# Third layer-1 rest product loaded ahead of the next quarter and used last, and a tile's gathers ended two slabs sooner, in a recommendation tower on one core

## The chip, the cores and the metric

The kernel runs on one NeuronCore of a Trainium2 chip. The metric is the device time of one execution in microseconds (us); lower is better. Nothing is shared with another core. The engines that matter are TensorE (PE, matrix products), VectorE (DVE), ScalarE (ACT), GpSimd (POOL, which also issues DMAs of its own), and SyncE (SP), which here only issues DMAs. "SPq" in a row is SP's queue issuing a DMA.

## The reference, cut to what matters

2048 samples. Each takes one row of 16 numbers out of each of 39 tables; `e` is then (sample, field, dim). Two layers of a compressed interaction network follow, and a small tower on their sums.

```
x1[b,s,d] = relu(sum_{h,m} e[b,h,d] * e[b,m,d] * W1[s,h,m] + b1[s])     # s = 0..127
x2[b,s,d] = relu(sum_{h,m} x1[b,h,d] * e[b,m,d] * W2[s,h,m] + b2[s])    # s = 0..127
z = concat(sum_d x1, sum_d x2)                                          # 256 per sample
h = relu(concat(z, dense) @ W_top1 + b); h = relu(h @ W_top2 + b); y = h @ W_top3
```

## The kernel before, in words

**Tiles, quarters, slabs, groups.** A tile `t` is 128 samples (16 tiles). Its 16 dims fall into four quarters `q` of four slabs `d`; a slab is one dim of 128 samples. Layer 2 goes slab by slab: for each of 10 groups `g` of four fields (the last has three) TensorE makes `parts` = x1 times W2 in three products of high and low halves (lines 1212 to 1214) into one of five banks of PSUM, so it can be at most five groups ahead of whoever empties them. ScalarE scales the parts of six groups by the field (line 778), VectorE scales and adds those of groups 1, 3, 6 and 9 (line 1067). GpSimd adds one half of ScalarE's lanes to the other by DMA (`add_halves`, line 600, then `add_more`, line 607), and VectorE folds what is left (`fold`, lines 943 to 955).

**Layer 1** is made a quarter ahead in the gaps of that loop. The 780 pairs of fields are laid out as six chunks of up to 128 products and a rest of 18 pairs. For a chunk, `one` and `other` are loaded (`spread_fields`) from a copy of the tile's fields in DRAM, `spread_from`; VectorE multiplies them (`make_pairs`, line 890); of the chunks 2 to 5 ScalarE and VectorE make high and low parts; TensorE adds each to `x1_sum` (`use_pairs`). The rest is made once a tile for all four quarters: `rest_pairs` and `rest_other` are loaded (`spread_rest`, lines 373 and 375, eight DMAs, called by `load_rest`), VectorE multiplies them (`make_rest`, line 904), ScalarE and VectorE split the product (`make_rest_high` 683, `make_rest_low` 913), and `copy_rest` brings 32 rows of a quarter into `rest` by three DMAs (lines 504 to 506). When the last product of a quarter is in, ScalarE takes `x1_high` from `x1_sum` (`keep_x1`, line 691) and VectorE `x1_low` and the running sum (`split_x1`, lines 922 and 927 or 932).

**Gathers.** GpSimd issues 39 indirect DMAs per tile into `rows` (line 571), some in each slab behind that slab's `add_halves` and `add_more`: of tile t + 2 fields 0 to 23 in the slabs 7 to 15 of tile t, and the other 15 in the slabs 0 to 5 of the tile after. ScalarE then copies `rows` to `fields` (`copy_fields`, line 743) at `FIELDS_AT`, quarter 1, slab 2, group 4; TensorE turns them, ScalarE keeps them (`KEEP_AT`, quarter 1, slab 3, group 4), and SP writes them to `spread_from` (`write_fields`, line 433) and reads them back as said.

**The order of the work is written out by hand.** Tables name the slab and group after which a step stands in an engine's program: in `PAIRS_AT`, `USE_AT`, `HIGH_AT`, `LOW_AT` the key is (slab, group) and the value (quarters ahead, chunk); `CHUNKS` means the rest. `REST_AT`, `REST_HIGH_AT`, `REST_LOW_AT` are (quarter, slab, group); `FIRST_...` hold in the first tile. An engine runs its program in order, so a step that waits holds everything behind it on that engine. The tiles 1 to 14 are a loop on the device, the tiles 0 and 15 are written out around it.

SP's order in the loop, before:

```
spread_fields(t + 1, 0); load_rest(t + 1); spread_fields(t + 1, 1)
copy_rest(t + 1, 0); copy_rest(t + 1, 1); spread_fields(t + 1, 2); copy_rest(t + 1, 2)
```

Of the kernel before, what the change touches and what calls it, by code (L numbers as in the profile page):

```python
# [7 lines left out]
DIM = 16  # L8
# [7 lines left out]
P = 128  # L16
TILES = BATCH // P
QUARTERS = 4
# [56 lines left out]
KEEP_AT = (1, 3, 4)  # L75
LATER_AT = (3, 4)
SOONER_AT = (3, 4)
USE_ORDER = [0, 1, 2, 3, CHUNKS, 4, 5]
PAIRS_AT = {(2, 1): (2, 0), (0, 1): (1, 1), (0, 3): (1, 2), (0, 6): (1, 3), (1, 1): (1, 4), (1, 3): (1, 5)}
USE_AT = {(3, 7): (2, 0), (0, 6): (1, 1), (1, 4): (1, 2), (1, 6): (1, 3), (1, 8): (1, CHUNKS),  # L80
          (2, 2): (1, 4), (2, 5): (1, 5)}
HIGH_AT = {(0, 7): (1, 2), (1, 0): (1, 3), (1, 5): (1, 4), (1, 7): (1, 5)}
LOW_AT = {(0, 9): (1, 2), (1, 1): (1, 3), (1, 6): (1, 4), (1, 9): (1, 5)}
REST_AT = (2, 2, 9)
REST_HIGH_AT = (2, 3, 4)
REST_LOW_AT = (2, 3, 9)
FIRST_REST_AT = (2, 3, 6)
FIRST_REST_HIGH_AT = (3, 0, 0)
FIRST_REST_LOW_AT = (3, 0, 3)
# [5 lines left out]
                (2, 4): (1, CHUNKS)}  # L95
FIRST_HIGH_AT = {(0, 5): (1, 2), (0, 8): (1, 3), (1, 2): (1, 4), (1, 5): (1, 5)}
FIRST_LOW_AT = {(0, 9): (1, 2), (1, 1): (1, 3), (1, 3): (1, 4), (1, 6): (1, 5)}
X1_AT = (2, 7)
SPLIT_AT = (2, 9)
FOLD_AT = {(0, 6): [1], (1, 6): [2], (2, 3): [3], (2, 6): [4], (3, 1): [5], (3, 3): [6], (3, 6): [7, 0]}  # L100
P1_AT = (0, 9)
P2_AT = (0, 3, 9)
AHEAD = 3
# [10 lines left out]


GATHER_SLAB = 7
EARLY_SLABS = 6
LATE_TABLES = 24
FIRST_TABLES = 20
BLOCK_FIELDS = P // DIM  # L120


# [41 lines left out]
def dlrm_tower(nc, dense_t, ids, tables, w1_a, w1_b, w1_rest_a, w1_rest_b, w2_t, b2, wt1, bt1, wt2, bt2, wt3, spread_from, out):  # L164
# [11 lines left out]
    with ctx:  # L176
# [3 lines left out]
        def sem(name):  # L180
            return ctx.enter_context(nc.semaphore(name))
# [160 lines left out]
        wt1_dense_loaded = sem("wt1_dense_loaded")  # L342

        USES = CHUNKS + 1
        REST_LOADS = 16 * 2 * QUARTERS
        REST_COPIES = 16 * 3
        TOP_LOADS = 6

# [19 lines left out]
        def spread_rest(eng):  # L368

            row = DIM * P  # L370
            for q in range(QUARTERS):
                rows_of = slice(REST * q, REST * q + REST_PAIRS)
                eng.dma_start(rest_pairs[rows_of, :],  # L373
                              from_dram(q, 1, [3 * row, 2], [2 * row, REST_HALF])).then_inc(rest_spread, 16)
                eng.dma_start(rest_other[rows_of, :],  # L375
                              from_dram(q, REST_PARTNER, [0, 2], [2 * row, REST_HALF])).then_inc(rest_spread, 16)

        def spread_other(eng, q, j):

# [13 lines left out]
        def _(sp):  # L393
# [101 lines left out]
            def copy_rest(t, q, begun=False):  # L495

                if not begun:
                    quarter = t * QUARTERS + q
                    sp.wait_ge(rest_low_made, t + 1)
                    sp.sem_inc(spread_begun)  # L500
                    sp.wait_ge(pairs_used, quarter * USES - 2 * USES + place(CHUNKS))
                    sp.sem_inc(spread_begun)
                of = slice(REST * q, REST * (q + 1))
# [7 lines left out]
            sp.wait_ge(ones_made, 2)  # L511
            spread_fields(0, 0, nth=0)
            spread_rest(sp)
            spread_fields(0, 1, nth=1)
# [3 lines left out]
            spread_fields(0, 2, nth=2)  # L518
# [5 lines left out]
            write_fields(1)  # L524
            spread_fields(1, 0)
            load_rest(1)
            spread_fields(1, 1)
            copy_rest(1, 0)
            copy_rest(1, 1)
# [3 lines left out]
            def tile(t, last=False):  # L533
                spread_fields(t, 3)
                copy_rest(t, 3)
                if last:

                    sp.wait_ge(rest_made, TILES)
                    sp.dma_start(wt1_dense, wt1[2 * P:2 * P + DENSE, :]).then_inc(wt1_dense_loaded, 16)
                else:  # L540
                    wait_spread_read(t)
                    write_fields(t + 1)
                    spread_fields(t + 1, 0)
                    load_rest(t + 1)
# [102 lines left out]
        def _(act):  # L647
# [54 lines left out]
            act.wait_ge(ones_made, 2)  # L702
# [5 lines left out]
            spread_other(act, 0, 0)  # L708
            for c in SPLIT:
                make_pairs_high(c, 0, nth=0)  # L710
            make_rest_high(0, first=True)
            keep_x1(0, 0, nth=0)

            def make_top_high(name, piece):

# [153 lines left out]
        def _(dve):  # L869
# [165 lines left out]
            make_pairs_low(5, 0)  # L1035
            make_pairs(0, 0, 0, nth=0)
            make_pairs(0, 0, 1, nth=0)
            make_rest(0)
            make_rest_low(0, first=True)
            dve.wait_ge(top_loaded, 16 * TOP_LOADS)  # L1040
            split_x1(0, 0, 0, nth=0)

            def tile(t, first=False, last=False):
                dve.wait_ge(act_fields_copied, t * 2 + 1)
# [73 lines left out]
        def _(pe):  # L1118
# [25 lines left out]
            def use_pairs(c, t, q, nth=None):  # L1144

                quarter = t * QUARTERS + q

                begins = c == (USE_ORDER if nth is None else HEAD_ORDER)[0]
                ends = nth is None and c == USE_ORDER[-1]
                if c == CHUNKS and nth == 0:  # L1150

                    pe.wait_ge(rest_made, 1)
                    nc.tensor.matmul(x1_sum[:], w1_rest_whole[:], rest_pairs[0:REST, :],
                                     start=False, stop=True).then_inc(pairs_used, 1)
                    return
                if c == CHUNKS:

                    pe.wait_ge(rest_copied[q % 2], t * (2 * REST_COPIES) + (q + 1) // 2 * REST_COPIES)
                    nc.tensor.matmul(x1_sum[:], w1_rest[:], rest[:, q % 2, :],
                                     start=False, stop=nth is not None).then_inc(pairs_used, 1)  # L1160
                    return
                if begins and nth != 0:
                    pe.wait_ge(x1_low_kept, quarter)
                    pe.wait_ge(p1_summed, quarter)
                k = chunk_size(c)
                if c in SPLIT:

                    s = SPLIT.index(c)
                    pe.wait_ge(pairs_low_made, quarter * NS + (s + 1))
                    low = pairs_low[0:k, s, :]  # L1170
                    nc.tensor.matmul(x1_sum[:], w1_high[0:k, s, :], pairs_high[0:k, s, :], start=begins, stop=False)  # L1171
                    nc.tensor.matmul(x1_sum[:], w1_low[0:k, s, :], pairs_high[0:k, s, :], start=False, stop=False)
                    nc.tensor.matmul(x1_sum[:], w1_high[0:k, s, :], low, start=False, stop=ends).then_inc(pairs_used, 1)  # L1173
# [211 lines left out]
```

## Time and profile before

| | us |
|---|---|
| median of three runs | 2493.28 (2488.12 to 2509.22) |
| the profiled execution | 2504.86 |
| its span, first to last instruction | 2502.9 |
| PE busy | 2189.9 (87%) |
| DVE busy | 1945.5 (78%) |
| ACT busy | 1892.6 (76%) |
| POOL busy | 1214.2 (49%) |

The profile is of one execution. Starts and lengths are in us; an idle time stands in brackets with what ended it. A slab is named by quarter, slab and group in the text, as (2,2,9). The mean clock granted to TensorE was 0.945 of full speed.

### The profile page before, as it was taken

To read this page: it belongs to the slowest core of one execution; us is meant where nothing else is said; L and a number is where in the kernel's file an instruction comes from. 1 tells how busy PE (TensorE), PEld (TensorE's weight loads), DVE (VectorE), ACT (ScalarE), POOL (GpSimd) and SP (SyncE) were. 2 spreads that over 40 slices of the span, in tenths; PEclk is the share of its full clock that TensorE was granted. 3 is DMA by queue.
4 is the path that set the end of the run, shared out by engine and by line. 5 is a ranking of instruction groups with operands and counts; after the bars stand their busy time and mean duration, and the time that the engine had idled before them with its cause. 6 is when DMAs were issued, how large, how long until landed. Compare 5 with 4: busy or idle time off the path is not lost.

```text
span 2502.9 us, 45164 instructions
## 1 busy us (share of the span) xinstructions
PE 2189.9 (87%) x9089; PEld 1741.8 (70%) x9089; DVE 1945.5 (78%) x5261; ACT 1892.6 (76%) x6628; POOL 1214.2 (49%) x1183
## 2 busy tenths in 40 slices
PE   0889989897998989979897997989899898998998
PEld 0677767676776767767676776767677676776776
DVE  1779878786887878778786887878788787877793
ACT  1778878786787778868786887778788777887794
POOL 7645454454545545444553555545454554544120
PEclk9999999899999989989998999999999999998999
DMA  3788787788778778767887878778778867877670
GB/s 102 161 170 170 159 168 147 160 175 165 145 160 171 153 162 178 157 144 155 170 170 154 169 155 171 139 166 176 161 158 159 184 139 165 178 157 147 135 147 17
DMA packets 173261, 389.31 MB, mean 156 GB/s; under 512 B 32066, under 2 KB 57474, under 8 KB 172882
## 3 DMA queue, kind: packets, MB, share of 16 engines
q0 software_dynamic: 94464, 273.82, 60.7%
q1 hardware_dynamic: 78160, 112.92, 15.2%
q14 instruction: 187, 1.52, 0.2%
q10 hardware_dynamic: 434, 0.79, 0.1%
q8 instruction: 16, 0.26, 0.0%
HBM read 98.91 MB, written 7.35 MB: 42 GB/s over the span
## 4 chain that ended last, share of the span: by engine, by line
PE 53%; DMA 16%; SPq 10%; issue 8%; DVE 5%; ACT 4%; POOL 3%; DVEq 1%; ACTq 0%; POOLq 0%
PE parts L1212 15%; PE parts L1214 14%; PE parts L1213 14%; DMA rest_other<-spread_from 11%; PE x_sum L1176 3%; DVE lanes L1067 3%; POOL rows L571 3%; ACT scaled L778 2%; DMA rows<-tbl,idx 2%; SPq L373 2%; SPq L375 2%; SPq L380 2%; DMA spread_from<-fields_t 2%; PE x_sum L1171 1%; PE x_sum L1173 1%
## 5 line engine op out<-in xcount | busy, mean ns | idle before, releaser
L1212 PE MATMUL parts<-w_high,x_high 128*128 128x512 f32 (+1 forms) x2560 | 1080.0, 422 | 237.7 <-DVE lanes L1067 175.0
L1067 DVE SCALAR_TENSOR_TENSOR lanes<-parts,act_fields,lanes 128x128 f32<-128x128 f32 x3328 | 949.7, 342 | 159.0 <-PE parts L1214 144.4
L778 ACT ACTIVATE scaled<-parts,act_fields 128x128 f32<-128x128 f32 x3072 | 880.6, 400 | 197.9 <-PE parts L1214 189.5
L1213 PE MATMUL parts<-w_low,x_high 128*128 128x512 f32 (+1 forms) x2560 | 1010.5, 395 | 2.8 <-issue 2.8
L1214 PE MATMUL parts<-w_high,x_low 128*128 128x512 f32 (+1 forms) x2560 | 1010.9, 395 | 0.0
L778 ACT ACTIVATE lanes<-parts,act_fields 128x128 f32<-128x128 f32 x3072 | 868.1, 416 | 126.7 <-PE parts L1214 110.5
L571 POOL DMA_INDIRECT rows<-tbl,idx x648 | 729.2, 1125 | 196.4 <-issue 190.1
L1212 PEld LDWEIGHTS parts<-w_high,x_high 128*128 128x128 f32 x2560 | 497.0, 194 | 386.5 <-DVE lanes L1067 199.6
L600 POOL DMA_DIRECT2D lanes<-scaled x256 | 246.5, 963 | 906.4 <-ACT scaled L778 878.5
L1213 PEld LDWEIGHTS parts<-w_low,x_high 128*128 128x128 f32 x2560 | 497.1, 194 | 125.3 <-issue 34.9
L1214 PEld LDWEIGHTS parts<-w_high,x_low 128*128 128x128 f32 x2560 | 494.9, 193 | 104.2 <-issue 3.0
L607 POOL DMA_DIRECT2D lanes<-lanes x256 | 285.6, 1116 | 125.1 <-DMA lanes<-scaled 106.5
L890 DVE TENSOR_TENSOR pairs<-one,other 128x512 f32<-128x512 f32 x384 | 261.1, 680 | 6.8 <-DMA one<-spread_from 6.8
L943 DVE TENSOR_TENSOR folded<-lanes 128x640 f32<-128x640 f32 x256 | 209.6, 819 | 35.9 <-DMA lanes<-lanes 20.7
L674 ACT ACTIVATE pairs_high<-pairs 128x512 fp32r<-128x512 f32 x256 | 178.6, 698 | 16.6 <-DVE pairs L890 16.6
L897 DVE TENSOR_TENSOR pairs_low<-pairs,pairs_high 128x512 fp32r<-128x512 f32 x256 | 174.6, 682 | 3.4 <-ACT pairs_high L674 3.1
L948 DVE TENSOR_TENSOR folded<-folded 128x512 f32<-128x512 f32 (+1 forms) x192 | 164.8, 858 | 0.1
L1176 PE MATMUL x_sum<-pairs,w 128*128 128x512 f32 x256 | 146.5, 657 | 0.0
L1067 DVE SCALAR_TENSOR_TENSOR lanes<-parts,act_fields,b_rows 128x128 f32<-128x128 f32 x256 | 88.2, 345 | 67.6 <-issue 48.8
L1171 PE MATMUL x_sum<-pairs_high,w_high 128*128 128x512 f32 x256 | 101.2, 395 | 14.0 <-DVE pairs_low L897 14.0
L904 DVE TENSOR_TENSOR rest_pairs<-rest_pairs,rest_other 128x512 f32<-128x512 f32 x16 | 11.1, 692 | 130.1 <-DMA rest_other<-spread_from 130.1
L1173 PE MATMUL x_sum<-pairs_low,w_high 128*128 128x512 f32 x256 | 100.7, 393 | 0.0
(118 smaller groups left out, 947.2 us busy)
## 6 DMA issues: line engine op xcount, KB each, us to landing
lanes<-scaled POOLq DMA_DIRECT2D x256, 768.0 KB, 6.1
lanes<-lanes POOLq DMA_DIRECT2D x256, 256.0 KB, 7.9
other<-spread_from SPq DMA_DIRECT2D x189, 234.0 KB
one<-spread_from SPq DMA_DIRECT2D x128, 234.0 KB
rows<-tbl,idx POOLq DMA_INDIRECT x648, 2.3
rest<-rest_high SPq DMA_DIRECT2D x126, 64.0 KB, 6.8
other<-spread_from SPq DMA_DIRECT2D x63, 66.0 KB
rest<-rest_low SPq DMA_DIRECT2D x63, 64.0 KB, 7.8
```

Of the source, the lines that this page charges most:

```text
L571: nc.gpsimd.indirect_dma_start(out=rows[:, f, :], out_offset=None, in_=tables[f], in_offset=bass.IndirectOffsetOnAxis(ap=rows_of[:, f:f + ...
L600: nc.gpsimd.dma_start(lanes[:, d, 0:HALF], scaled[:, d % 2, :], accum_op=ALU.add).then_inc(halves_added[d], 16)
L607: nc.gpsimd.dma_start(lanes[:, d, HALF - MORE:HALF], lanes[:, d, 0:MORE], accum_op=ALU.add).then_inc(more_added[d], 16)
L674: nc.scalar.activation(pairs_high[0:n, SPLIT.index(c), :], pairs[0:n, c, :], ACT.Copy).then_inc(pairs_high_made, 1)
L778: last_one = nc.scalar.activation(into, parts[:, g % BANKS, S2 * j:S2 * (j + 1)], ACT.Copy, scale=act_fields[:, m, i:i + 1])
L890: nc.vector.tensor_tensor(out=pairs[0:k, c, :], in0=one[0:k, q % 2, i, :], in1=other[0:k, q % 2, j, :], op=ALU.mult).then_inc(pairs_made, 1)
L943: nc.vector.tensor_tensor(out=folded[:, d, :], in0=lanes[:, d, MORE:MORE + FOLDED * S2], in1=lanes[:, d, MORE + FOLDED * S2:LANES * S2], o ...
L1067: nc.vector.scalar_tensor_tensor(out=into, in0=part, scalar=scale, in1=into if made else b2_rows[:], op0=ALU.mult, op1=ALU.add).then_inc(t ...
L1176: nc.tensor.matmul(x1_sum[:], w1[0:k, c, :], pairs[0:k, c, :], start=begins, stop=False).then_inc(pairs_used, 1)
L1212: nc.tensor.matmul(into, high, w2_high[:, w], start=True, stop=False)
L1213: nc.tensor.matmul(into, high, w2_low[:, w], start=False, stop=False)
L1214: nc.tensor.matmul(into, low, w2_high[:, w], start=False, stop=True).then_inc(parts_made, 1)
```

## The change

1. The rest's loads are four instead of eight: each run of nine pairs is loaded for all four quarters at once, 36 rows a DMA, so the rows of a quarter lie four apart and `copy_rest` takes every fourth row. The bytes are the same.
2. `load_rest(t + 1)` stands in front of `spread_fields(t + 1, 0)` on SP, no longer behind it.
3. `make_rest` moves from (2,2,9) to (2,3,3), `make_rest_high` from (2,3,4) to (2,3,7), `make_rest_low` from (2,3,9) to (3,0,1).
4. The rest is used last: TensorE's use moves from (1,8) to (2,7); `keep_x1` from (2,7) to (2,8), `split_x1` from (2,9) to (3,1). Around it on VectorE the product of chunk 0 two quarters ahead moves from (2,1) to (2,9) and fold 5 from (3,1) to (2,9).
5. Gathers: 27 instead of 24 in the slabs 7 to 15, the other 12 in the slabs 0 to 3 (`EARLY_SLABS` 4); in the first tile 24 instead of 20 stand ahead of the loop and 15 in four slabs.
6. For the very first quarter the rest is loaded, multiplied and used by itself (`spread_first_rest`, two DMAs), and the tile's whole rest comes behind `split_x1`; SP's first orders are changed to fit.

```
-USE_ORDER = [0, 1, 2, 3, CHUNKS, 4, 5]
-PAIRS_AT = {(2, 1): (2, 0), (0, 1): (1, 1), (0, 3): (1, 2), (0, 6): (1, 3), (1, 1): (1, 4), (1, 3): (1, 5)}
+USE_ORDER = [0, 1, 2, 3, 4, 5, CHUNKS]
+PAIRS_AT = {(2, 9): (2, 0), (0, 1): (1, 1), (0, 3): (1, 2), (0, 6): (1, 3), (1, 1): (1, 4), (1, 3): (1, 5)}
-          (2, 2): (1, 4), (2, 5): (1, 5)}                # USE_AT, with (1, 8): (1, CHUNKS) before
+          (2, 5): (1, 5), (2, 7): (1, CHUNKS)}
-REST_AT = (2, 2, 9); REST_HIGH_AT = (2, 3, 4); REST_LOW_AT = (2, 3, 9)
+REST_AT = (2, 3, 3); REST_HIGH_AT = (2, 3, 7); REST_LOW_AT = (3, 0, 1)
-X1_AT = (2, 7); SPLIT_AT = (2, 9);  FOLD_AT ... (3, 1): [5]
+X1_AT = (2, 8); SPLIT_AT = (3, 1);  FOLD_AT ... (2, 9): [5]
-EARLY_SLABS = 6; LATE_TABLES = 24; FIRST_TABLES = 20
+EARLY_SLABS = 4; LATE_TABLES = 27; FIRST_TABLES = 24
...
         def spread_rest(eng):
             row = DIM * P
-            for q in range(QUARTERS):
-                rows_of = slice(REST * q, REST * q + REST_PAIRS)
+            half = QUARTERS * REST_HALF
+            for run, (_, _, field, partner, _, by) in enumerate(REST_RUNS):
+                rows_of = slice(half * run, half * (run + 1))
                 eng.dma_start(rest_pairs[rows_of, :],
-                              from_dram(q, 1, [3 * row, 2], [2 * row, REST_HALF])).then_inc(rest_spread, 16)
+                              from_dram(0, field, [by * row, REST_HALF], [QCOLS, QUARTERS])).then_inc(rest_spread, 16)
                 eng.dma_start(rest_other[rows_of, :],
-                              from_dram(q, REST_PARTNER, [0, 2], [2 * row, REST_HALF])).then_inc(rest_spread, 16)
+                              from_dram(0, partner, [by * row, REST_HALF], [QCOLS, QUARTERS])).then_inc(rest_spread, 16)
+        def spread_first_rest(eng):
+            eng.dma_start(first_pairs[0:REST_PAIRS, :],
+                          from_dram(0, 1, [3 * row, 2], [2 * row, REST_HALF])).then_inc(first_rest_spread, 16)
+            eng.dma_start(first_other[0:REST_PAIRS, :],
+                          from_dram(0, REST_PARTNER, [0, 2], [2 * row, REST_HALF])).then_inc(first_rest_spread, 16)
...
                     write_fields(t + 1)
+                    load_rest(t + 1)
                     spread_fields(t + 1, 0)
-                    load_rest(t + 1)
                     spread_fields(t + 1, 1)
...
             make_pairs(0, 0, 1, nth=0)
+            dve.wait_ge(first_rest_spread, 2 * 16)
+            nc.vector.tensor_tensor(out=first_pairs, in0=first_pairs, in1=first_other,
+                                    op=ALU.mult).then_inc(first_rest_made, 1)
+            dve.wait_ge(top_loaded, 16 * TOP_LOADS)
+            split_x1(0, 0, 0, nth=0)
             make_rest(0)
             make_rest_low(0, first=True)
-            dve.wait_ge(top_loaded, 16 * TOP_LOADS)
-            split_x1(0, 0, 0, nth=0)
```

## Rows read from the trace of the kernel before

**Rows 1.** The page: busy time of each engine.

```profile
PE 2189.9 (87%) x9089; PEld 1741.8 (70%) x9089; DVE 1945.5 (78%) x5261; ACT 1892.6 (76%) x6628; POOL 1214.2 (49%) x1183
```

**Rows 2.** Waits over the whole span: total us, times, longest.

```profile
DVE rest_pairs L904 <- DMA rest_other<-spread_from: 130.1, 16, 11.2
...
ACT fields L743 <- DMA rows<-tbl,idx: 72.2, 15, 5.2
...
DVE x_low L922 <- ACT x_high L691: 63.4, 16, 4.6
...
DVE lanes L1067 <- issue: 56.1, 15, 5.5
...
DVE folded L943 <- DMA lanes<-lanes: 20.7, 14, 4.3
```

**Rows 3.** VectorE in order of time; first rest product, loop starts of two tiles.

```profile
74.55 0.69 DVE L904 TENSOR_TENSOR rest_pairs<-rest_pairs,rest_other 128x512 f32<-128x512 f32 x1 [2.16 <-DMA rest_other<-spread_from]
...
370.73 0.35 DVE L1067 SCALAR_TENSOR_TENSOR lanes<-parts,act_fields,b_rows 128x128 f32<-128x128 f32 x1 [4.32 <-issue]
...
2153.55 0.35 DVE L1067 SCALAR_TENSOR_TENSOR lanes<-parts,act_fields,b_rows 128x128 f32<-128x128 f32 x1 [4.41 <-issue]
```

**Rows 4.** VectorE in order of time, one tile of the loop.

```profile
1265.07 0.35 DVE L1067 SCALAR_TENSOR_TENSOR lanes<-parts,act_fields,b_rows 128x128 f32<-128x128 f32 x1 [4.11 <-issue]
...
1287.53 0.68 DVE L922 SCALAR_TENSOR_TENSOR x_low<-x_sum,x_high 128x512 fp32r<-128x512 f32 x1
...
1323.26 0.69 DVE L922 SCALAR_TENSOR_TENSOR x_low<-x_sum,x_high 128x512 fp32r<-128x512 f32 x1 [4.17 <-ACT x_high L691]
...
1356.75 0.68 DVE L922 SCALAR_TENSOR_TENSOR x_low<-x_sum,x_high 128x512 fp32r<-128x512 f32 x1
...
1368.40 0.69 DVE L904 TENSOR_TENSOR rest_pairs<-rest_pairs,rest_other 128x512 f32<-128x512 f32 x1 [10.38 <-DMA rest_other<-spread_from]
...
1400.63 0.68 DVE L922 SCALAR_TENSOR_TENSOR x_low<-x_sum,x_high 128x512 fp32r<-128x512 f32 x1
```

**Rows 5.** TensorE in order of time, the same tile.

```profile
1321.66 0.50 PE L1212 MATMUL parts<-w_high,x_high 128*128 128x512 f32 x1 [3.85 <-ACT scaled L778]
...
1370.18 0.80 PE L1212 MATMUL parts<-w_high,x_high 128*128 128x512 f32 x1 [10.52 <-DVE lanes L1067]
```

**Rows 6.** Stretches: us, busy time by engine (PE, PEld, DVE, ACT, POOL), granted clock, DMA share, GB/s.

```profile
1322.00:1326.00 4.00, 4.00 (x15) 3.22 (x14) 2.74 (x7) 3.92 (x15) 1.25 (x3) 0.57 0.00 0
1326.00:1356.00 30.00, 30.00 (x133) 24.40 (x132) 26.07 (x72) 26.09 (x94) 14.44 (x16) 1.00 0.97 202
1363.00:1374.00 11.00, 3.81 (x9) 2.67 (x9) 5.59 (x16) 2.86 (x10) 0.00 (x0) 0.53 0.40 96
...
1265.00:1413.00 148.00, 130.50 (x553) 104.92 (x553) 119.51 (x327) 115.60 (x410) 75.38 (x73) 0.95 0.80 163
2302.00:2440.00 138.00, 131.03 (x545) 103.87 (x544) 117.62 (x323) 116.33 (x411) 30.97 (x36) 0.95 0.73 139
```

**Rows 7.** SP's queue in order of time, the same tile.

```profile
1334.68 0.91 SPq L465 DMA_DIRECT2D one<-spread_from  x1
...
1342.61 0.66 SPq L373 DMA_DIRECT2D rest_pairs<-spread_from  x1
...
1348.47 0.69 SPq L375 DMA_DIRECT2D rest_other<-spread_from  x1
```

**Rows 8.** GpSimd in order of time: last gather of a tile; a slab with three gathers, start to start.

```profile
1316.51 0.94 POOL L571 DMA_INDIRECT rows<-tbl,idx  x1 [0.30 <-issue]
...
2291.84 0.98 POOL L600 DMA_DIRECT2D lanes<-scaled  x1 [3.68 <-ACT scaled L778]
...
2300.63 1.01 POOL L600 DMA_DIRECT2D lanes<-scaled  x1
```

**Rows 9.** The gathers and the copies of the rest by themselves: ns min/median/max; us to landing.

```profile
L571 POOL DMA_INDIRECT rows<-tbl,idx x648: 940/1065/2023, 3.1 to 2305.5; - x162
...
DMA to landing us min/median/max: 2.0/7.2/11.7
```

More of the change, by code:

```diff
@@ L77 @@
 SOONER_AT = (3, 4)
-USE_ORDER = [0, 1, 2, 3, CHUNKS, 4, 5]
-PAIRS_AT = {(2, 1): (2, 0), (0, 1): (1, 1), (0, 3): (1, 2), (0, 6): (1, 3), (1, 1): (1, 4), (1, 3): (1, 5)}
-USE_AT = {(3, 7): (2, 0), (0, 6): (1, 1), (1, 4): (1, 2), (1, 6): (1, 3), (1, 8): (1, CHUNKS),
-          (2, 2): (1, 4), (2, 5): (1, 5)}
+USE_ORDER = [0, 1, 2, 3, 4, 5, CHUNKS]
+PAIRS_AT = {(2, 9): (2, 0), (0, 1): (1, 1), (0, 3): (1, 2), (0, 6): (1, 3), (1, 1): (1, 4), (1, 3): (1, 5)}
+USE_AT = {(3, 7): (2, 0), (0, 6): (1, 1), (1, 4): (1, 2), (1, 6): (1, 3), (2, 2): (1, 4),
+          (2, 5): (1, 5), (2, 7): (1, CHUNKS)}
 HIGH_AT = {(0, 7): (1, 2), (1, 0): (1, 3), (1, 5): (1, 4), (1, 7): (1, 5)}
 LOW_AT = {(0, 9): (1, 2), (1, 1): (1, 3), (1, 6): (1, 4), (1, 9): (1, 5)}
-REST_AT = (2, 2, 9)
-REST_HIGH_AT = (2, 3, 4)
-REST_LOW_AT = (2, 3, 9)
+REST_AT = (2, 3, 3)
+REST_HIGH_AT = (2, 3, 7)
+REST_LOW_AT = (3, 0, 1)
 FIRST_REST_AT = (2, 3, 6)
@@ L97 @@
 FIRST_LOW_AT = {(0, 9): (1, 2), (1, 1): (1, 3), (1, 3): (1, 4), (1, 6): (1, 5)}
-X1_AT = (2, 7)
-SPLIT_AT = (2, 9)
-FOLD_AT = {(0, 6): [1], (1, 6): [2], (2, 3): [3], (2, 6): [4], (3, 1): [5], (3, 3): [6], (3, 6): [7, 0]}
+X1_AT = (2, 8)
+SPLIT_AT = (3, 1)
+FOLD_AT = {(0, 6): [1], (1, 6): [2], (2, 3): [3], (2, 6): [4], (2, 9): [5], (3, 3): [6], (3, 6): [7, 0]}
 P1_AT = (0, 9)
@@ L116 @@
 GATHER_SLAB = 7
-EARLY_SLABS = 6
-LATE_TABLES = 24
-FIRST_TABLES = 20
+EARLY_SLABS = 4
+LATE_TABLES = 27
+FIRST_TABLES = 24
 BLOCK_FIELDS = P // DIM
@@ L222, in dlrm_tower @@
         ident = sb("ident", [P, P])
+        first_pairs = folded[0:REST, 0, 0:QCOLS]
+        first_other = folded[0:REST, 1, 0:QCOLS]
         wt1_dense = rest_other[0:DENSE, :]
@@ L299, in dlrm_tower @@
         rest_spread = sem("rest_spread")
+        first_rest_spread = sem("first_rest_spread")
+        first_rest_made = sem("first_rest_made")
         pairs_made = sem("pairs_made")
@@ L344, in dlrm_tower @@
         USES = CHUNKS + 1
-        REST_LOADS = 16 * 2 * QUARTERS
+        REST_LOADS = 16 * 4
         REST_COPIES = 16 * 3
@@ L370, in spread_rest @@
             row = DIM * P
-            for q in range(QUARTERS):
-                rows_of = slice(REST * q, REST * q + REST_PAIRS)
+            half = QUARTERS * REST_HALF
+            for run, (_, _, field, partner, _, by) in enumerate(REST_RUNS):
+                rows_of = slice(half * run, half * (run + 1))
                 eng.dma_start(rest_pairs[rows_of, :],
-                              from_dram(q, 1, [3 * row, 2], [2 * row, REST_HALF])).then_inc(rest_spread, 16)
+                              from_dram(0, field, [by * row, REST_HALF], [QCOLS, QUARTERS])).then_inc(rest_spread, 16)
                 eng.dma_start(rest_other[rows_of, :],
-                              from_dram(q, REST_PARTNER, [0, 2], [2 * row, REST_HALF])).then_inc(rest_spread, 16)
+                              from_dram(0, partner, [by * row, REST_HALF], [QCOLS, QUARTERS])).then_inc(rest_spread, 16)
+        def spread_first_rest(eng):
+            row = DIM * P
+            eng.dma_start(first_pairs[0:REST_PAIRS, :],
+                          from_dram(0, 1, [3 * row, 2], [2 * row, REST_HALF])).then_inc(first_rest_spread, 16)
+            eng.dma_start(first_other[0:REST_PAIRS, :],
+                          from_dram(0, REST_PARTNER, [0, 2], [2 * row, REST_HALF])).then_inc(first_rest_spread, 16)
         def spread_other(eng, q, j):
@@ L502, in copy_rest @@
                     sp.sem_inc(spread_begun)
-                of = slice(REST * q, REST * (q + 1))
+                of = slice(q, P, QUARTERS)
                 sp.dma_start(rest_bits[0:REST, q % 2, :], rest_high_bits[of, :]).then_inc(rest_copied[q % 2], 16)
@@ L510, in _ @@
             sp.wait_ge(fields_out, 16 * OUT_DMAS)
-            sp.wait_ge(ones_made, 2)
+            sp.wait_ge(ones_made, 4)
             spread_fields(0, 0, nth=0)
+            spread_first_rest(sp)
+            spread_fields(0, 1, nth=1)
             spread_rest(sp)
-            spread_fields(0, 1, nth=1)
+            spread_fields(0, 2, nth=2)
             sp.wait_ge(rest_low_made, 1)
@@ L517, in _ @@
             copy_rest(0, 2, begun=True)
-            spread_fields(0, 2, nth=2)
             spread_fields(0, 3)
@@ L524, in _ @@
             write_fields(1)
+            load_rest(1)
             spread_fields(1, 0)
-            load_rest(1)
             spread_fields(1, 1)
@@ L701, in _ @@
             keep_first_fields_t()
-            act.wait_ge(ones_made, 2)
             act.wait_ge(first_out, 16 * (BLOCKS_T - 2))
@@ L710, in _ @@
                 make_pairs_high(c, 0, nth=0)
+            keep_x1(0, 0, nth=0)
             make_rest_high(0, first=True)
-            keep_x1(0, 0, nth=0)
             def make_top_high(name, piece):
@@ L1006, in keep_h1_low @@
                                             op=ALU.subtract).then_inc(h1_low_kept, 1)
+            nc.vector.memset(first_pairs, 1.0).then_inc(ones_made, 1)
+            nc.vector.memset(first_other, 1.0).then_inc(ones_made, 1)
             nc.vector.memset(rest_pairs[:], 1.0).then_inc(ones_made, 1)
@@ L1148, in use_pairs @@
                 begins = c == (USE_ORDER if nth is None else HEAD_ORDER)[0]
-                ends = nth is None and c == USE_ORDER[-1]
                 if c == CHUNKS and nth == 0:
-                    pe.wait_ge(rest_made, 1)
-                    nc.tensor.matmul(x1_sum[:], w1_rest_whole[:], rest_pairs[0:REST, :],
+                    pe.wait_ge(first_rest_made, 1)
+                    nc.tensor.matmul(x1_sum[:], w1_rest_whole[:], first_pairs,
                                      start=False, stop=True).then_inc(pairs_used, 1)
@@ L1159, in use_pairs @@
                     nc.tensor.matmul(x1_sum[:], w1_rest[:], rest[:, q % 2, :],
-                                     start=False, stop=nth is not None).then_inc(pairs_used, 1)
+                                     start=False, stop=True).then_inc(pairs_used, 1)
                     return
@@ L1172, in use_pairs @@
                     nc.tensor.matmul(x1_sum[:], w1_low[0:k, s, :], pairs_high[0:k, s, :], start=False, stop=False)
-                    nc.tensor.matmul(x1_sum[:], w1_high[0:k, s, :], low, start=False, stop=ends).then_inc(pairs_used, 1)
+                    nc.tensor.matmul(x1_sum[:], w1_high[0:k, s, :], low, start=False, stop=False).then_inc(pairs_used, 1)
                     return
```

## The prediction

> **What bounds the kernel now.** I read the page first: TensorE is busy for 2189.9 of 2502.9 us, the next two engines for under 80% [rows 1]. So TensorE's work is the floor, and what can be won is the 313 us in which it stands. Then the list of waits, to see who holds it: VectorE waits 130.1 us for the loads of the rest, ScalarE 72.2 us for the gathers, VectorE 63.4 us for ScalarE's `x1_high` and 56.1 us for "issue" [rows 2]. The counts, 15 or 16, say that each comes about once a tile. Then one tile in order of time, to see whether these holes reach TensorE:
>
> - (1,2,4), `copy_fields`: ScalarE waits 72.2 / 15 = 4.8 us for the last gather [rows 2], which GpSimd issues only at 1316.51 [rows 8]. `keep_x1` is queued behind it, so VectorE waits 4.17 us in front of `x1_low` [rows 4], and TensorE, its five banks full, 3.85 us [rows 5].
> - (2,2,9), `make_rest`: VectorE waits 10.38 us in this tile [rows 4], TensorE 10.52 us [rows 5]. Over the loop it is (130.1 - 2.16) / 15 = 8.5 us.
> - The turn of VectorE's loop: 4.11 us of "issue" at 1265.07 [rows 4].
>
> After each hole TensorE's granted clock is at the lower level for a while: 0.57 of full speed in 1322 to 1326 and 0.53 in 1363 to 1374, against 1.00 in 1326 to 1356, when it ran without a gap [rows 6]. So a hole costs more than its length.
>
> **The pace without holes.** From the loop starts of two tiles twelve apart, a tile takes (2153.55 - 370.73) / 12 = 148.6 us [rows 3]. The four `x1_low` cut it into quarters [rows 4]. From the first to the second are 35.73 us, less the hole of 4.17: 31.6. From the second to the third 33.49, in which VectorE has no hole but TensorE comes out of one at the low clock and does the five turns besides. From the third to the fourth 43.88, less 10.38: 33.5, again with the low clock. I take 31.6 for a quarter (7.9 for a slab), 0.9 for the turns (an estimate: four products' time at 30 us for 133 [rows 6]), and leave the loop's turn at 4.1: 4 x 31.6 + 0.9 + 4.1 = 131.4 us. A check: the last tile has neither gathers nor the rest's wait, but has the top's pieces and fresh code, and takes about 138 us [rows 6].
>
> **The change part by part.**
>
> *Gathers.* The same 39 per tile; the last leaves GpSimd behind slab 3 rather than slab 5. ScalarE asks in slab 6, and two slabs are 2 x 7.9 = 15.8 us against a wait of 4.8. The wait goes, with `x1_low`'s behind it. Worth 4.17 us and the low clock that follows: 33.49 - 31.6 - 0.9 = 1.0, so 5.2 us a tile. What is paid for it is that thirteen slabs in a row have three gathers, where some had two; three slabs have none.
>
> *Rest.* Before, its eight loads start at 1342.61, are issued by 1349.16, and are in at 1368.40, 19.2 us after the last issue [rows 4, 7]. Copies of the rest, 64 KB each, land in 7.2 us in the median and 11.7 at most [rows 9]. Now the loads start where `spread_fields(t + 1, 0)` did, 1334.68, and four issues at about 0.7 us each end at 1337.6 [rows 7]. With the landing between 2.0 (the shortest of the copies) and 19.2 us they are in between 1339.6 and 1356.8. I take 8 us, near the copies', as 36 rows of 2 KB are 72 KB against their 64. VectorE asks at (2,3,3): before at 1358.0 (1368.40 - 10.38), now eight of its terms, a fold and `x1_low`'s place in the order further on, about 3 us, less the 2 us or so by which the stretch in front gets shorter: about 1359. Even at the worst landing it does not wait. Worth 8.5 us and the low clock, 33.5 - 31.6 = 1.9: 10.4 us a tile.
>
> The Trainium skill, "DMA: Bandwidth & Descriptors", the section "Why a DMA increments its semaphore by 16 and not by 1", says that a DMA runs on as many engines, 16 at most, as divide the slowest dimension of both of its patterns. By that rule the old loads (18 rows from 2 runs) ran on 2 engines and the new ones (36 from 9) run on 9; the slow landing of 19.2 us agrees, and the new loads would be near the short end. The sum above holds without it.
>
> What the loads are moved past on SP: `spread_fields(t + 1, 0)`, whose eight loads start 3 us later. Their first reader, chunk 0 two quarters ahead, moves from (2,1) to (2,9), some 6 us later, so nothing is lost. `spread_fields(t + 1, 1)` starts 3 us sooner, as four issues are gone. The first `copy_rest` waits for `make_rest_low`, now at (3,0,1); its use is at (3,2,7), more than two slabs or 16 us on, against a landing of 11.7 at most [rows 9].
>
> *Order at the quarter's end.* `x1_sum` is closed at (2,7) instead of (2,5). ScalarE reads it at (2,8), VectorE at (3,1), and TensorE needs it empty at (3,7). Behind VectorE's group 1 stand `x1_low` and the running sum, 0.68 us each [rows 4], before it is empty; TensorE has groups 6 and 7 to do from the moment group 1's bank is free, six products or 1.35 us at the pace above. So between 0 and about 0.5 us a quarter; I take 0.2, 0.8 a tile. VectorE's own work is the same.
>
> *The start.* The first rest product no longer waits 2.16 us [rows 3], but the tile's whole rest now stands between `split_x1` and the loop: three operations in a chain, some 2 us at 0.69 each [rows 3], and perhaps a load. From -2 to +4 us; I take +1. The two new memsets lie under the load of the weights, at the very start.
>
> *The loop's turn.* VectorE's code ahead of its loop grows by a few instructions. Nothing in the trace says whether 4.1 us depends on that: from 0 to 8.2; I take no change.
>
> **Sum.** 148.6 - 131.4 = 17.2 us a tile at best; the pieces give 5.2 + 10.4 = 15.6, and the rest of the 17.2 is what TensorE loses after the loop's turn, which stays. So 15.6 x 15 = 234. The first tile's waits are of the same kind. Against it: 0.8 x 15 = 12 at the quarters' ends; 1 at the start; and what DMAs and GpSimd give back. DMA engines are busy 0.80 of 148 us, 118 us [rows 6], which in 133 us is 0.89. In the 30 us at 0.97 TensorE never stood [rows 6], so I expect only the folds' wait for `add_more`, 20.7 us in all [rows 2], to double: 20. The profiled run: 2504.86 - 234 + 12 + 1 + 20 = 2304. It lay 11.6 above the median; 2493.28 - 201 = **2292 us**.
>
> **The rivals.**
>
> *A. GpSimd becomes the bound.* A slab with three gathers took 2300.63 - 2291.84 = 8.79 us from one `add_halves` to the next at its longest, most of it without idle time, against 7.9 for TensorE's [rows 8]. If all thirteen slabs ran so: 13 x 8.79 + 3 x 7.9 = 138 us a tile, a saving of 10.6 x 15 = 159: 2334 us. Against it: in that very slab GpSimd first waited 3.68 us for ScalarE [rows 8], outside the 8.79, so it had room behind it. Single gathers took 0.94 to 2.02 us [rows 9]. The Trainium skill, "SBUF — State Buffer", the section "SBUF: two separate sides", warns that GpSimd cannot write descriptors while VectorE runs an instruction of a two-port mode; the spread of the gathers' times would fit it, and more gathers per slab meet it more often.
>
> *B. The rest's wait stays.* If what makes the landing slow is the burst of loads in quarter 2 and not these eight, a landing of over 21 us would be needed to make VectorE wait again. With the whole wait left only the gathers' 5.2 x 15 = 78 is won: 2415 us. Against it: the copies in the same queue land in 11.7 at most [rows 9].
>
> *C. The loop's turn moves.* Fourteen turns at 0 or 8.2 us: 2292 -/+ 57, 2235 or 2349.
>
> *D. Slower than before, by GpSimd.* The mechanism of A further on: `add_halves` is issued late, ScalarE waits for its buffer `scaled`, TensorE for ScalarE. Equal to before is a tile of 148.6 us, (148.6 - 3 x 7.9) / 13 = 9.6 us for each of the thirteen slabs; from there it is slower. At 10 us, 153.7 a tile, it would be 2493 + 5.1 x 15 = 2570. It needs every such slab to be 0.8 us longer than the longest that I found.
>
> *E. Nothing gained:* both waits replaced by another of their length, for instance the loads of quarter t + 1, 0 late. They now start 3 us later for a reader that comes 6 us later, so this speaks against itself: 2480 to 2500.
>
> **Chances.** The forecast 0.64, A 0.16, C 0.08 (half each way), B 0.05, D 0.03, E 0.04. The forecast's own width is from 2250 (nothing given back, 2493 - 234 = 2259, and some of TensorE's loss at the turn besides) to 2330. For eight in ten I go to A and both ends of C, and a part of the way to B: **2236 to 2375**. A measurement of this kernel tells about 1% from no change. Faster by over 1%: 0.93; within 1%: 0.04; slower: 0.03.
>
> **What would show it.** Right: `make_rest` without idle time before it; `copy_fields` and `x1_low` too; tiles of 132 to 135 us; a mean clock near 0.98; DMA share in the loop 0.87 to 0.9; GpSimd's wait for ScalarE, in the slabs with three gathers, smaller but there. Wrong: GpSimd without idle time in slabs 7 to 15 and ScalarE waiting for DMA `lanes<-scaled` (A, D); "DMA rest_other" still above 2 us a tile (B); "issue" before VectorE's first term far from 4.1 us (C); TensorE's `x_sum` products waiting for VectorE at (3,7) or for the copies at (2,7), which I priced at 0.2 and at nothing.

## The result, and the profile after

The changed kernel takes 2250.84 us in the median of four runs (2244.26 to 2257.92), against 2492.44 for the kernel before: a ratio of 0.902, 95% interval 0.8969 to 0.9071. The profiled execution took 2244.26 us, its span 2242.3, against 2504.86 and 2502.9.

The page of the changed kernel, the busy time and the chain that ended last:

```profile
PE 2121.5 (95%) x9089; PEld 1688.5 (75%) x9089; DVE 1932.4 (86%) x5264; ACT 1886.4 (84%) x6628; POOL 1223.2 (55%) x1186
...
PE 80%; DVE 6%; issue 6%; DMA 3%; ACT 2%; POOL 2%; DVEq 1%; SPq 0%; ACTq 0%; POOLq 0%
```

TensorE stands for 121 us where it stood for 313 [rows 1]. That is 192 of the 260.6 us by which the spans differ; the other 68 are TensorE's own busy time, 2189.9 before and 2121.5 now, with the same 9089 matmuls: the mean clock granted to it was 0.945 before and is 0.992 now.

Its waits over the span (total us, times, longest), beside [rows 2]:

```profile
POOL lanes L614 <- ACT scaled L791: 569.0, 159, 13.6
...
DVE lanes L1085 <- issue: 33.8, 10, 3.8
PE parts L1229 <- DVE lanes L1085: 33.2, 13, 3.2
...
DVE folded L956 <- DMA lanes<-lanes: 7.3, 4, 4.3
```

The rows of the rest's loads, of the gathers and of `x1_high` in the loop are gone. What is left in the loop is its turn, the way from VectorE's last instruction of one pass to the first of the next. TensorE's longest other wait, 51.8 us in all for the first tile's fields, lies ahead of the loop. VectorE in order of time, starts of two tiles thirteen apart (the last is tile 15, written out behind the loop), and between them one tile, beside [rows 3, 4]:

```profile
339.62 0.35 DVE L1085 SCALAR_TENSOR_TENSOR lanes<-parts,act_fields,b_rows 128x128 f32<-128x128 f32 x1 [2.46 <-PE parts L1231]
...
1256.43 0.35 DVE L1085 SCALAR_TENSOR_TENSOR lanes<-parts,act_fields,b_rows 128x128 f32<-128x128 f32 x1 [2.89 <-issue]
...
1280.88 0.68 DVE L935 SCALAR_TENSOR_TENSOR x_low<-x_sum,x_high 128x512 fp32r<-128x512 f32 x1
...
1312.37 0.68 DVE L935 SCALAR_TENSOR_TENSOR x_low<-x_sum,x_high 128x512 fp32r<-128x512 f32 x1
...
1344.44 0.68 DVE L935 SCALAR_TENSOR_TENSOR x_low<-x_sum,x_high 128x512 fp32r<-128x512 f32 x1
...
1346.67 0.68 DVE L917 TENSOR_TENSOR rest_pairs<-rest_pairs,rest_other 128x512 f32<-128x512 f32 x1
...
1376.75 0.68 DVE L935 SCALAR_TENSOR_TENSOR x_low<-x_sum,x_high 128x512 fp32r<-128x512 f32 x1
...
2039.50 0.35 DVE L1085 SCALAR_TENSOR_TENSOR lanes<-parts,act_fields,b_rows 128x128 f32<-128x128 f32 x1 [3.07 <-PE parts L1231]
```

A tile takes (2039.50 - 339.62) / 13 = 130.8 us, before 148.6. The quarters between the `x_low` are 31.5, 32.1 and 32.3 us, and neither `x_low` nor the rest's product has an idle time in brackets. SP's queue and GpSimd in the same tile, beside [rows 7] and [rows 8]:

```profile
1320.23 0.85 SPq L378 DMA_DIRECT2D rest_pairs<-spread_from  x1
...
1324.11 1.22 SPq L380 DMA_DIRECT2D rest_other<-spread_from  x1
```

```profile
1287.76 1.01 POOL L614 DMA_DIRECT2D lanes<-scaled  x1
...
1295.84 1.02 POOL L614 DMA_DIRECT2D lanes<-scaled  x1
```

The loads are issued by 1325.3, 21 us before VectorE asks. GpSimd has slabs, as this one of 8.08 us with three gathers, in which it comes to the next `add_halves` without idle time: 48 of 208 between 339 and 2039 us, at most three in a row (before 24 of 184, at most two). Over that tile and over the thirteen, columns as in [rows 6]:

```profile
1256.00:1387.00 131.00, 127.40 (x553) 102.42 (x553) 118.51 (x327) 116.22 (x415) 75.52 (x73) 1.00 0.89 182
...
339.00:2039.00 1700.00, 1662.46 (x7177) 1332.36 (x7178) 1541.47 (x4238) 1496.27 (x5325) 976.22 (x935) 1.00 0.89 183
```

So over thirteen tiles TensorE stands for 37.5 us, 2.9 us a tile.

### The profile page after: what moved, and what is told of

Its sections match the earlier page's. It is cut to its first block, busy times and chain, and to the rows that moved or that the text cites. A ratio compares the mean times of both kernels' runs of the same rounds, so it can differ in the third digit from the quotient of the medians.

```text
span 2242.3 us, 45094 instructions
## 1 busy us (share of the span) xinstructions
PE 2121.5 (95%) x9089; PEld 1688.5 (75%) x9089; DVE 1932.4 (86%) x5264; ACT 1886.4 (84%) x6628; POOL 1223.2 (55%) x1186
## 3 DMA queue, kind: packets, MB, share of 16 engines
q14 instruction: 186, 1.52, 0.2%
## 4 chain that ended last, share of the span: by engine, by line
PE 80%; DVE 6%; issue 6%; DMA 3%; ACT 2%; POOL 2%; DVEq 1%; SPq 0%; ACTq 0%; POOLq 0%
PE parts L1229 22%; PE parts L1231 22%; PE parts L1230 22%; PE x_sum L1193 4%; DVE lanes L1085 3%; PE x_sum L1188 3%; PE x_sum L1189 3%; PE x_sum L1190 3%; DMA lanes<-scaled 2%; POOL rows L585 2%; ACT scaled L791 1%; DVE folded L961 1%; PE x_sum L1176 0%; DVE relu_sum L968 0%; DVE pairs L903 0%
## 5 line engine op out<-in xcount | busy, mean ns | idle before, releaser
L1229 PE MATMUL parts<-w_high,x_high 128*128 128x512 f32 (+1 forms) x2560 | 1050.5, 410 | 39.0 <-DVE lanes L1085 33.2
L1230 PE MATMUL parts<-w_low,x_high 128*128 128x512 f32 (+1 forms) x2560 | 989.7, 387 | 3.5 <-issue 3.5
L1231 PE MATMUL parts<-w_high,x_low 128*128 128x512 f32 (+1 forms) x2560 | 991.1, 387 | 0.0
L585 POOL DMA_INDIRECT rows<-tbl,idx x651 | 742.1, 1140 | 198.4 <-issue 195.5
L1229 PEld LDWEIGHTS parts<-w_high,x_high 128*128 128x128 f32 x2560 | 483.2, 189 | 175.7 <-DVE lanes L1085 54.0
L1230 PEld LDWEIGHTS parts<-w_low,x_high 128*128 128x128 f32 x2560 | 483.2, 189 | 118.9 <-issue 31.6
L1231 PEld LDWEIGHTS parts<-w_high,x_low 128*128 128x128 f32 x2560 | 482.2, 188 | 102.1 <-issue 3.7
L621 POOL DMA_DIRECT2D lanes<-lanes x256 | 280.0, 1094 | 162.1 <-DMA lanes<-scaled 146.5
L1193 PE MATMUL x_sum<-pairs,w 128*128 128x512 f32 x256 | 135.1, 610 | 5.1 <-DVE pairs L903 5.1
L1189 PE MATMUL x_sum<-pairs_high,w_low 128*128 128x512 f32 x256 | 100.8, 394 | 0.0
```

Source lines behind the costliest of these rows:

```text
L585: nc.gpsimd.indirect_dma_start(out=rows[:, f, :], out_offset=None, in_=tables[f], in_offset=bass.IndirectOffsetOnAxis(ap=rows_of[:, f:f + ...
L621: nc.gpsimd.dma_start(lanes[:, d, HALF - MORE:HALF], lanes[:, d, 0:MORE], accum_op=ALU.add).then_inc(more_added[d], 16)
L1229: nc.tensor.matmul(into, high, w2_high[:, w], start=True, stop=False)
L1230: nc.tensor.matmul(into, high, w2_low[:, w], start=False, stop=False)
L1231: nc.tensor.matmul(into, low, w2_high[:, w], start=False, stop=True).then_inc(parts_made, 1)
```

## The experiments

Each ratio is to the kernel before, timed in turns on the same chip, with its 95% interval. The median of before was between 2492 and 2507 us from one comparison to the next, so ratios are compared and not medians; 0.01 is 25 us.

**1. The changed kernel with the gathers as before.**

```
-EARLY_SLABS = 4; LATE_TABLES = 27; FIRST_TABLES = 24
+EARLY_SLABS = 6; LATE_TABLES = 24; FIRST_TABLES = 20
```

> The changed kernel with the gathers as before: 24 tables in the slabs 7 to 15, 15 in the slabs 0 to 5, 20 ahead of the first tile. My theory, that the two waits add up: the wait of the copy of the fields comes back at about 4.8 us a tile, and with it about 5.2 us a tile of time, so 2251 + 78 = about 2329 us. Rival, that the low clock after a hole is what costs, and that in the changed kernel a hole costs more because nothing else is late: up to 8 us a tile, 2370. Rival, that the wait is mostly hidden in the changed kernel since VectorE asks for the first-layer sum later, at slab 3 group 1: under 2 us a tile, 2280 or less.

2332.03 us, ratio 0.9313 (0.9281 to 0.9345). The wait is back, 76.0 us in 15 times against 72.2, and TensorE stands for ScalarE as long as in the kernel before (61.0 us in 19 times there):

```profile
ACT fields L756 <- DMA rows<-tbl,idx: 76.0, 15, 5.4
...
PE parts L1229 <- ACT scaled L791: 61.7, 20, 4.2
```

In the changed kernel the gathers are worth 0.9313 - 0.902 = 0.029 of the time, 73 us; forecast 78. That `x1_low` is asked for later hides next to nothing of it.

**2. The kernel before with the new gathers alone.**

> The kernel before with only the gathers changed (27, 12 in four slabs, 24 in the first tile). If the two waits add up: the wait of the copy of the fields is gone, the wait for the rest's loads stays near 8.5 us a tile, 2492 - 78 = about 2414 us. If the one takes the other's place, since VectorE reaches the rest's product sooner while its loads are not sooner: the wait for the rest grows to 11 us or more, and the time is 2450 or above.

2410.14 us, ratio 0.9611 (0.9575 to 0.9647): 0.039, 97 us. The row of the fields is gone, the rest's wait is

```profile
DVE rest_pairs L904 <- DMA rest_other<-spread_from: 145.4, 16, 11.4
```

against 130.1 [rows 2], so 1 us a tile of one wait turned into the other. It did not take its place. With experiment 1 the savings of the two parts are 0.039 and 0.069, together 0.108 against the measured 0.098: they add up but for a tenth. The gathers are worth 97 us alone and 73 on top of the rest.

**3. The kernel before with only the shape of the rest's loads changed** (with the separate load for the first quarter; the SP order, the place of the product, the order of use and the gathers put back). The edit is against the changed kernel and cut; the order of use is put back as in experiment 8.

```
-                    load_rest(t + 1); spread_fields(t + 1, 0)
+                    spread_fields(t + 1, 0); load_rest(t + 1)
...
-REST_AT = (2, 3, 3); REST_HIGH_AT = (2, 3, 7); REST_LOW_AT = (3, 0, 1)
+REST_AT = (2, 2, 9); REST_HIGH_AT = (2, 3, 4); REST_LOW_AT = (2, 3, 9)
```

> The kernel before with only the shape of the rest's loads changed, four of 72 KB instead of eight of 36 KB a tile (and the separate load for the very first quarter); place on SP, place of the product, the order of use and the gathers as before. Theory of the few engines: the old loads are slow because they run on few DMA engines, so the new ones land within some 8 us of their last issue at about 1346 of the old trace, before VectorE asks at 1358: the wait is gone by the shape alone, 2492 - 156 = about 2336 us. Theory of the burst: the loads are slow because of all that is in flight in that quarter; only three microseconds of issue are won, the wait is 5 us a tile, about 2440 us.

2346.57 us, ratio 0.9358 (0.9322 to 0.9394). The list of waits has no row of the rest any more. The shape alone wins 0.064 where the whole of the rest's part wins 0.069, and their intervals overlap.

**4. The changed kernel with the loads behind the next quarter's again.**

> The changed kernel with the rest's loads behind those of the next quarter again, all else as changed. Theory of the few engines: with the new shape they land within 8 us, the product is asked for at slab 3, no wait, 2251 us, same within 1%. Theory of the place: the wait comes back in part, 3 to 6 us a tile, 2300 to 2340 us.

2256.62 us, ratio 0.901 (0.8981 to 0.9039), the same as the changed kernel. With the new shape the place on SP is worth nothing that can be measured, though a trace of it is seen: VectorE's folds wait for `add_more`

```profile
DVE folded L956 <- DMA lanes<-lanes: 38.9, 16, 4.2
```

where it was 7.3 us, two microseconds a tile more. Part of it is met at the turn of the loop, whose idle time is 2.4 us there on average against 3.2. That a wait of VectorE of this length costs nothing measurable will matter below.

**5. The kernel before with two dimensions swapped.** The decisive one (edit cut): eight loads of 36 KB in the old place, but nine pairs outside and two runs inside, and the weights' rows to match.

```
-REST_RUNS = [(0, 1, 1, REST_PARTNER, REST_HALF, 2), (REST_HALF, 1, 4, REST_PARTNER, REST_HALF, 2)]
+REST_RUNS = [(0, 2, 1, REST_PARTNER, REST_HALF, 2), (1, 2, 4, REST_PARTNER, REST_HALF, 2)]
-      from_dram(q, 1, [3 * row, 2], [2 * row, REST_HALF])
+      from_dram(q, 1, [2 * row, REST_HALF], [3 * row, 2])
-      from_dram(q, REST_PARTNER, [0, 2], [2 * row, REST_HALF])
+      from_dram(q, REST_PARTNER, [2 * row, REST_HALF], [0, 2])
```

> The kernel before, with the two outer dimensions of each of the rest's eight loads swapped (nine pairs outside, two runs inside) and the rows of the weights laid out to match: the same eight DMAs of the same 36 KB in the same place. Theory of the few engines: the loads ran on two of the DMA engines, as two was the outermost size in DRAM, and now run on nine; they land as the four did in the shape experiment, the wait of VectorE is gone or under 1.5 us a tile, 2492 less 130 to 160, about 2350 us. Theory of the burst or of the number of DMAs: nothing changes, 8.5 us of wait a tile, about 2492 us.

2341.24 us, ratio 0.9364 (0.9315 to 0.9413). The rest's product, sixteen times, with nothing that it waited for:

```profile
L904 DVE TENSOR_TENSOR rest_pairs<-rest_pairs,rest_other x16: 677/679/681, 72.6 to 2100.9; 128x512 f32<-128x512 f32 x16
its engine sat idle before it (us, times) until:
who waited for it (us, times):
  ACT rest_high L683: 2.6, 1
```

SP's queue, the last of a tile's eight loads:

```profile
1263.77 0.73 SPq L375 DMA_DIRECT2D rest_other<-spread_from  x1
```

The product of that tile started at 1272.23, also without idle time. Neither the number of DMAs, nor their bytes, nor their place was changed. The 8.5 us a tile were a matter of the order of two dimensions. The Trainium skill, "DMA: Bandwidth & Descriptors", the section "Why a DMA increments its semaphore by 16 and not by 1", has a rule that would explain it: the outermost sizes of both patterns set the number of DMA engines, so two before and nine with the swap. The trace agrees in the landing, 19.2 us before and 7.7 at most now. It does not show which engine moved which packet, and no run gives these loads an outermost size other than 2 and 9, so the mechanism is argued and only the effect of the order is shown.

**6. The changed kernel with eight loads in the old shape, in the new place.**

> The changed kernel with the rest loaded by eight DMAs in the old shape, in the new place on SP and read in the new place. My recorded sum: even at the old landing of 19.2 us behind the last issue (about 3 us later than with four) VectorE does not wait, 2251 to 2265 us. Rival: the slow loads also hold what stands behind them on the same DMA engines, so that the next quarter's chunks come late or the wait at the rest comes back with 2 to 6 us a tile: 2280 to 2340 us.

2279.78 us, ratio 0.913 (0.908 to 0.918): 0.011 or 27 us slower than the changed kernel. The product itself waits only in the first tile. But the next quarter's products and the folds now wait:

```profile
DVE folded L955 <- DMA lanes<-lanes: 26.6, 16, 4.2
...
DVE pairs L902 <- DMA other<-spread_from: 12.3, 13, 1.6
```

The rival was right in kind, and its range began where the time lies: slow loads in front hold what comes behind them. Against experiment 2, which has the same slow loads in the old place, the new place with the later reader and the new order (and the first quarter's own load) still wins 0.9611 - 0.913 = 0.048: it cures the rest's own wait and leaves a part of the price.

**7. All 39 gathers in the slabs 7 to 15.** `LATE_TABLES = 39`, 4.33 a slab.

> The changed kernel with all 39 gathers of a tile in the slabs 7 to 15 (4.33 a slab instead of 3), none in the slabs 0 to 6. The rival of the prediction in which GpSimd becomes the bound: a slab with four gathers takes GpSimd about 8.8 + 1.4 = 10.2 us at its longest and 8.5 us when its own waits are short, against TensorE's 7.9, so nine slabs cost 0.6 to 2 us each: 5 to 18 us a tile, 2330 to 2520 us. If there is slack in the issue of the halves (ScalarE needs them only two slabs later) and the seven free slabs catch up: under 2 us a tile, 2250 to 2280 us.

2297.28 us, ratio 0.919 (0.914 to 0.924): 0.017 or 42 us slower, 2.8 us a tile, below my 5 to 18 and above the 2 of the slack. The way is the one that was named: halves issued late,

```profile
DVE folded L956 <- DMA lanes<-lanes: 67.9, 32, 4.5
ACT scaled L791 <- DMA lanes<-scaled: 58.7, 33, 5.7
```

against 7.3 and 7.8 us in the changed kernel. The halves did not take longer to land, 7.1 us in the median against 9.4, so it is their issue that is late. So with 4.33 gathers a slab GpSimd issues the halves too late. That the seven free slabs make good the rest of the delay is my reading, not shown by a run.

**8. The changed kernel with the old order of use.** `USE_ORDER`, `PAIRS_AT`, `USE_AT`, `X1_AT`, `SPLIT_AT` and `FOLD_AT` as before.

> The changed kernel with the order of layer 1 as before: the rest used in slab 1, x1_high at slab 2 group 7, x1_low at slab 2 group 9, chunk 0 two quarters ahead at slab 2 group 1, fold 5 at slab 3 group 1. My recorded price of the new order is 0.8 us a tile, so undoing it gives 2251 - 12 = about 2239 us, within 0.6% of the changed kernel. Rival: the new order is worth something by itself, since ScalarE no longer waits for the last product and the copies have longer: 2265 us or more.

2241.76 us in six runs, ratio 0.8944 (0.8899 to 0.8989) against 0.902 (0.8969 to 0.9071). The intervals overlap: 0.008 or 19 us less by the ratios, 9 by the medians, on either side of the recorded 12 and in its direction, not settled. The recorded rival, that the new order is worth something by itself (2265 us or more), is refuted.

**9 to 12. The turn of VectorE's loop.** Pairs of a wait that is already met and a semaphore count are put in front of VectorE's loop, where it waits for the gathers of the first tile anyway. The loop is untouched.

```
             dve.wait_ge(w1_loaded, 4 * 16)
+            for _ in range(32):
+                dve.wait_ge(w1_loaded, 4 * 16)
+                dve.sem_inc(padded)
```

> The changed kernel with 32 pairs of a wait that is already met and a semaphore count put in front of VectorE's loop, in its idle time at the start; the loop itself is the same. If the turn of the loop (about 3.2 us of issue a tile) depends on where its code lies: it changes by 1 us a tile or more, 14 us or more in all, and the idle time before the first term of a tile shows it. If it is a fixed price: 2251 us within 0.5%.

> The kernel before with the same 32 pairs in front of VectorE's loop. Its turn costs 4.1 us of issue and the low clock after it. If what the pad moves is where the loop's code lies: the idle time before the first term of a tile goes, 2492 - 60 = about 2430 us. If the two kernels' loops differ in length so that 32 pairs don't fit here: no change, 2492 us.

> The changed kernel with 16 pairs instead of 32. If the turn is cheap only where the loop's first instructions fall in a certain place, 16 pairs give something between: an idle time of 1 to 3.2 us before the first term, 2200 to 2251 us. If any shift would do: 2191 us.

> The changed kernel with 64 pairs instead of 32. If the place counts within blocks of code and a block is as long as 64 pairs or an even part of it, this is as the changed kernel without a pad, 2251 us; if what counts is only the distance from the start, or the pad's own effect at the start, 2191 us or less.

| kernel | median, us | ratio (interval) |
|---|---|---|
| changed, 16 pairs | 2201.83 | 0.8792 (0.8747 to 0.8836) |
| changed, 32 pairs | 2191.38 | 0.8768 (0.8722 to 0.8814) |
| changed, 64 pairs | 2190.43 | 0.8748 (0.8704 to 0.8792) |
| before, 32 pairs | 2435.88 | 0.9722 (0.9671 to 0.9773) |

With 32 pairs VectorE comes round its loop like this:

```profile
1226.37 0.86 DVE L1089 SCALAR_TENSOR_TENSOR lanes<-parts,act_fields,lanes 128x128 f32<-128x128 f32 x3
1227.66 0.35 DVE L1089 SCALAR_TENSOR_TENSOR lanes<-parts,act_fields,b_rows 128x128 f32<-128x128 f32 x1 [0.44 <-PE parts L1235]
```

and in the thirteen tiles from 339 to 1993 us TensorE is busy for 1650.16 of 1654 us, at the full clock:

```profile
339.00:1993.00 1654.00, 1650.16 (x7182) 1330.13 (x7182) 1539.02 (x4236) 1493.77 (x5327) 984.65 (x937) 1.00 0.91 189
```

In the kernel before, the pad takes "issue" in front of VectorE's first term from 56.1 [rows 2] to

```profile
DVE lanes L1071 <- issue: 4.8, 10, 0.9
```

and leaves the two other waits. So the turn cost 0.025 to 0.028 of the time in both kernels, 63 to 69 us, more than its idle time: that falls from 3.2 to 0.4 us on average in thirteen turns of the changed kernel, 36 us, and from 4.0 to 0.5 in the kernel before, 46. Of the 52.6 us between the spans of the changed kernel and of the one with 32 pairs, 14.5 are TensorE's busy time (2121.5 and 2107.0). It is decided by what stands in front of the loop. Only the turns back to the loop's start are cured. The step out of the loop into the written-out last tile keeps its idle time in all four padded kernels, 3.2 to 3.6 us:

```profile
1993.25 0.35 DVE L1089 SCALAR_TENSOR_TENSOR lanes<-parts,act_fields,b_rows 128x128 f32<-128x128 f32 x1 [3.52 <-PE parts L1235]
```

That the place of the code in memory is what counts is only argued: a period of 64 pairs, which one form of that theory asked for, is not there, 32 and 64 pairs give the same, and the DMA queue of the instructions moved as much with the pad as without (1.53 MB against 1.52). With 16 an idle time of 0.9 to 1.9 us behind TensorE stays at the turns, and most of the gain is there already.

## Why the prediction was right, and where it was off

- **The two waits, right.** Both went, in all tiles, and the tile came down to 130.8 us; recorded were 131.4 without holes and 132 to 135 with what would be given back. The DMA share, 0.89, is as forecast; the mean clock of the profiled execution was 0.992 where I had written 0.98. The four loads took 5.1 us to issue (1320.23 to 1325.3), not 3, which the room in front of the reader covered.
- **The gathers' term, 78 us:** 73 us in the changed kernel, 97 alone.
- **The rest's term, 156 us:** 0.069 or 172 us by experiment 1, 0.064 or 160 by the shape alone. The recorded reason was half right. I let earlier issue, faster landing and a later reader share it, and held that the sum would stand without the rule on the engines. In this kernel it would have stood, with 27 us less (experiment 6). But shape alone is enough, and place adds nothing to it (experiment 4).
- **The mis-sized term is what is given back, 33 us of the sum.** The ratio of 0.902 is a saving of 244 us where 201 were forecast. By experiment 1 the gathers' part of it is 73 (forecast 78), and all the rest of the change, costs included, wins 172 where the sum has 156 - 33 = 123. That is 49 more. The 20 us for the folds did not come: their wait, which I doubled to 41, fell from 20.7 to 7.3 us, and when experiment 4 brought it to 38.9 the time stayed the same. Without the 20 us the forecast would have been 2272. For the 12 us at the quarters' ends experiment 8 speaks, unsettled, and not against them. The shorter turn (3.9 us before on average, 3.2 now) gives some 11 us by its length. What is left of the miss, some 18 us of 49, no run settles.
- **Why the folds wait less is open.** The fast loads alone do not do it: the wait was 27.7 us in experiment 3 and 23.9 in experiment 5, more than in the kernel before. The gathers alone brought 11.5 (experiment 2). In the changed kernel both the shape (26.6 with the old one, experiment 6) and the place (38.9, experiment 4) matter.
- **The turn, 4.1 us left as it was:** 3.2 in the changed kernel on average (2.89 at the turn into the tile shown, 3.07 on the way out of the loop). It was named as the unknown with 57 us on either side. The changed kernel did not touch it; the pads did, by 63 us, so the lower end was real. What the turn depends on was not known to me, and is known now only as far as the pads show.
- **Rivals.** A, GpSimd as the bound: not at three a slab: GpSimd comes late to one slab in four, catches up within three, and ScalarE's wait for it is 7.8 us in all, after 3.7. The gathers took 1.14 us each on average, after 1.13, so more of them per slab did not slow them. With 4.33 a slab the rival's mechanism appears, at 2.8 us a tile. B: refuted by experiments 3 and 5. C: did not come with this change. D and E: no sign at three gathers a slab.

## What to carry to other kernels

Look at the outermost dimension of both patterns of each small DMA before moving it in a queue: here the order of two dimensions was worth 6%, and with the order right the place in the queue was worth nothing. With the old order, moving the loads and their reader still won 5%, so a move can hide the cause without removing it. Holes on different engines that come once a tile add up if TensorE is the floor (here but for a tenth), and each is worth its length and the low clock behind it. Where a device loop shows "issue" in front of the first instruction of each pass, try a few idle instructions ahead of the loop; the changed kernel with 32 or 64 pairs is the fastest version of this study.

## What the runs showed of the hardware

- A DMA of 36 KB in 2 KB rows from DRAM, eight in a row, landed 19.2 us behind the last issue with 2 as the outermost size. With 9 the last was issued by 1264.50 in experiment 5 and its reader started at 1272.23 without idle time, so it had landed within 7.7 us.
- Such slow loads held other transfers: with them in front, folds waited 26.6 us in all and products 12.3, against 7.3 for the folds and no wait for `other` in the changed kernel. The folds' wait depends on more than that: it was 38.9 us with fast loads further back in the queue.
- The turn of VectorE's loop cost 3.3 to 4.4 us of idle time in the kernel before and 2.3 to 3.8 in the changed one, 0.9 to 1.9 with 16 pairs of instructions in front of the loop, and 0.4 to 0.5 with 32 or 64. The step from the loop into the code behind it kept 3.2 to 3.6 us with every pad.
- The same 9089 matmuls took TensorE 2189.9 us at a mean granted clock of 0.945 and 2121.5 at 0.992.
- `add_halves` took longer to land in the changed kernel, 9.4 us in the median against 6.1, and still held nobody for long: ScalarE waited 7.8 us for it in all. The pace is not the reason by itself: with the new gathers alone it was 9.2 us at 2410 us, with 64 pairs 8.1 at 2190.
